# Two mixtures of experts: tiles of one expert become tiles of two 64-row pieces with an expert each

**Trace summary.** How to read it: one execution, slowest core, us unless ns; L and a number is a source line. 1 busy time by engine, 2 the same in 40 slices (tenths; PEclk the granted TensorE clock), 3 DMA queues, 4 the chain that set the end, 5 groups by cost and what they waited for, 6 DMA issues and landing times.

```text
span 629.5 us, 9922 instructions
## 1 busy us (share of the span) xinstructions
PE 517.1 (82%) x3222; PEld 344.8 (55%) x3222; DVE 368.1 (58%) x857; ACT 248.2 (39%) x546; POOL 236.7 (38%) x240
## 2 busy tenths in 40 slices
PE   4987879997899958953979898745699999999970
PEld 3454546556588847632546455545366666666640
DVE  4559766644565445655767864489954445445433
ACT  1425536660233313300546565414244444444330
POOL 2223220010343461242403600140458777777650
PEclk9999979997799989965989999955699999999995
DMA  8887260058142441785525803640334454454446
GB/s 295 102 104 102 36 135 3 12 234 277 34 143 94 123 129 60 104 153 120 69 33 78 294 2 138 248 197 28 105 71 82 80 84 74 77 84 75 69 48 209
DMA packets 36658, 69.30 MB, mean 110 GB/s; under 512 B 7172, under 2 KB 29140, under 8 KB 35720
## 3 DMA queue, kind: packets, MB, share of 16 engines
q0 software_dynamic: 14832, 32.00, 28.2%
q1 hardware_dynamic: 21496, 36.69, 19.2%
q10 hardware_dynamic: 288, 0.05, 0.0%
HBM read 39.84 MB, written 16.01 MB: 89 GB/s over the span
## 4 chain that ended last, share of the span: by engine, by line
PE 63%; DMA 14%; DVE 11%; issue 5%; ACT 3%; POOL 3%; SPq 1%; POOLq 0%; ACTq 0%; DVEq 0%
PE bank L1853 16%; PE bank L1874 9%; PE bank L1679 5%; PE bank L1649 5%; DMA big<-mT 4%; PE bank L1629 4%; PE bank L1571 3%; PE bank L1593 3%; DVE mx L1131 3%; PE bank L1835 2%; PE bank L1797 2%; PE bank L1862 2%; PE bank L1850 2%; POOL ptm L628 2%; PE bank L1632 2%
## 5 line engine op out<-in xcount | busy, mean ns | idle before, releaser
L1131 DVE TENSOR_REDUCE mx<-bank 128x4 f32<-128x512 f32 (+2 forms) x96 | 98.0, 1041 | 42.3 <-PE bank L1632 41.7
L830 ACT ACTIVATE ptm<-bank 128x512 f32<-128x512 f32 x160 | 92.9, 597 | 59.6 <-PE bank L1652 56.8
L1853 PE MATMUL bank<-big,ptm 128*128 x308 | 115.9, 499 | 0.0
L696 POOL DMA_INDIRECT ptm<-token_rows,token x77 | 76.4, 992 | 88.9 <-DVE token L1359 44.1
L706 POOL DMA_INDIRECT sums<-ptm,token x47 | 74.2, 1580 | 30.9 <-ACT ptm L909 28.3
L463 POOL DMA_DIRECT2D big<-parts x72 | 39.0, 548 | 109.3 <-PE bank L1652 40.4
L1874 PE MATMUL bank<-big,ptm 128*128 (+1 forms) x308 | 79.9, 381 | 0.0
L1649 PE MATMUL bank<-big 98*128 98x128 bf16 (+3 forms) x256 | 67.3, 307 | 15.3 <-DMA big<-mT 10.9
L1629 PE MATMUL bank<-big 96*128 96x128 bf16 (+3 forms) x256 | 64.7, 320 | 12.2 <-DMA big<-parts 6.8
L1853 PEld LDWEIGHTS bank<-big,ptm 128*128 128x128 f32 x308 | 55.3, 196 | 26.2 <-issue 23.5
L1453 DVE TENSOR_SCALAR tok<-bank 128x256 f32<-128x256 f32 x47 | 20.0, 425 | 75.2 <-PE bank L1853 73.2
(11 more groups left out here) (180 smaller groups left out, 851.7 us busy)
## 6 DMA issues: line engine op xcount, KB each, us to landing
big<-parts POOLq DMA_DIRECT2D x72, 128.0 KB, 6.0
big<-in_moe_dram SPq DMA_DIRECT2D x1, 6144.0 KB, 19.3
big<-in_moe_dram POOLq DMA_DIRECT2D x1, 4096.0 KB, 13.2
results<-ptm SPq DMA_DIRECT2D x30, 128.0 KB, 1.7
big<-in_moe_dram SPq DMA_DIRECT2D x1, 3456.0 KB, 12.0
big<-parts SPq DMA_DIRECT2D x24, 128.0 KB, 5.7
modbc<-modulation_rows SPq DMA_DIRECT2D x2, 1024.0 KB, 4.6
big<-in_moe_dram SPq DMA_DIRECT2D x1, 2048.0 KB, 7.8
```

What stands on the lines that cost most here:

```text
L696: nc.gpsimd.indirect_dma_start(out=xt[:, i % 4, :], out_offset=None, in_=(halves[i // PART] if l == 0 else tokens_dram)[:, :], in_offset=b ...
L830: nc.scalar.activation(dst, src, ACT.Exp).then_inc(b_exp[l], 1)
L1131: nc.vector.tensor_reduce(mx[:, g % 2, :].rearrange("p (j i) -> p j i", j=HG)[:, j0:j0 + n, i], a_view(c), AX.X, ALU.max).then_inc(a_max[l ...
L1853: last = nc.tensor.matmul(dst, xtT[:, off % 2, k, :], moe_w1(l, k, e), start=False, stop=(k == KD - 1))
```

**Starting point.**

| | before |
|---|---|
| time, median of 3 runs | 634.42 us (633.58 to 636.45) |
| the profiled execution: time, span | 631.48 us, 629.5 us |
| busy over the span: PE, VectorE, ScalarE, GpSimd | 82%, 58%, 39%, 38% |
| in 500 to 540 us (layer 1's mixture): PE, VectorE, ScalarE, GpSimd | 40.00, 19.21, 17.32, 30.53 us |
| granted TensorE clock in that stretch | 1.00 of full speed |
| in 450 to 460 us (its start): PE busy, granted clock | 9.99 us, 0.71 |

**Reference program.**

```python
def _L0_ffn_ref(x, gate_w, gate_b, bias, w1, b1, w2, b2):       # E, TOP_K, H = 8, 2, 176
    scores = xf @ gate_w.T + gate_b + bias
    top_scores, top_idx = jax.lax.top_k(scores, TOP_K)
    gates = jax.nn.softmax(top_scores, axis=-1)
    h = jax.nn.silu(jnp.einsum('td,ehd->teh', xf, w1) + b1)
    y = jnp.einsum('teh,edh->ted', h, w2) + b2
    ...
def _L1_ffn_ref(x, norm_w, gate_w, gate_b, w1, b1, w2, b2):     # E, TOP_K, I = 16, 4, 256
    ...
    h = jnp.einsum('mh,eoh->emo', t, w1) + b1[:, None, :]
    a = jnp.minimum(h[..., ::2], LIMIT)
    b = jnp.clip(h[..., 1::2], -LIMIT, LIMIT)
    act = a * jax.nn.sigmoid(ALPHA * a) * (b + 1.0)
    y = jnp.einsum('emi,edi->emd', act, w2) + b2[:, None, :]
    ...
```

**Change tried.** A tile now consists of two pieces of 64 places, each piece with an expert of its own. Lists of experts are padded to 64 and not to 128, so the fixed number of tiles falls from 30 to 24 in layer 0 and from 47 to 40 in layer 1. Each product becomes two, one per half of the output's 128 partitions. The first piece takes its weights where they lie; the second piece's w1 is copied by VectorE, and its w2 by ScalarE, into one of two fixed places in turn. Each bias matmul also becomes two, over rows that mark the piece's expert. GpSimd no longer clears the rows of biases. The loops of layer 1 on VectorE and ScalarE are unrolled.

```diff
-PART = (S * TOPK[0] - EXPERTS[0]) // P + EXPERTS[0]
-SLOTS_T = [B * PART, (T * TOPK[1] - EXPERTS[1]) // P + EXPERTS[1]]
+PIECE = P // 2
+PART = ((S * TOPK[0] - EXPERTS[0]) // PIECE + EXPERTS[0] + 1) // 2
+SLOTS_T = [B * PART, ((T * TOPK[1] - EXPERTS[1]) // PIECE + EXPERTS[1] + 1) // 2]
...
+                def act_last(i):
...
+                    if i >= 2:
+                        act.wait_ge(y_ps[l], i - 1)
+                    e = second_expert(l, i, mybir.EngineType.Activation)
+                    nc.scalar.activation(second_w2[l][:, i % 2, :], moe_last(l, e), ACT.Copy).then_inc(last_copied, 1)
...
+                def dve_first(i):
...
+                    if i >= 2:
+                        dve.wait_ge(h_ps[l], i - 1)
+                    e = second_expert(l, i, mybir.EngineType.DVE)
+                    nc.vector.tensor_copy(second_w1[l][:, i % 2, :], moe_first(l, e)).then_inc(first_copied, 1)
...
+                    elif 0 <= off - 1 < n:
                         dve_gate(ii, off - 1)
+                    if off == 0:
+                        dve_first(0)
+                    if off + 1 < n:
+                        dve_first(off + 1)
...
-                    nc.tensor.matmul(dst, ones_b[0:BIAS_ROWS, :], moe_bias(l, 0, HB[l], e), start=True, stop=False)
+                    for a in range(2):
+                        nc.tensor.matmul(dst[a * PIECE:(a + 1) * PIECE, :], rows_of_piece(l, 2 * i + a), moe_bias(l, 0, HB[l]), start=True, stop=False)
                     pe.wait_ge(xT_sb[l], i + 1)
+                    pe.wait_ge(first_copied, l * SLOTS_T[0] + i + 1)
                     for k in range(KD):
-                        last = nc.tensor.matmul(dst, xtT[:, off % 2, k, :], moe_w1(l, k, e), start=False, stop=(k == KD - 1))
+                        nc.tensor.matmul(dst[0:PIECE, :], xtT[:, off % 2, k, 0:PIECE], moe_w1(l, k, e), start=False, stop=(k == KD - 1))
+                        last = nc.tensor.matmul(dst[PIECE:P, :], xtT[:, off % 2, k, PIECE:P],
+                                                second_w1[l][:, i % 2, k * HB[l]:(k + 1) * HB[l]], start=False, stop=(k == KD - 1))
...
+                    pe.wait_ge(last_copied, l * SLOTS_T[0] + i + 1)
                     for k in range(2):
-                        last = nc.tensor.matmul(dst, hidT[0:HK[l], off % 2, k, :], moe_w2(l, k, e), start=False, stop=(k == 1))
+                        nc.tensor.matmul(dst[0:PIECE, :], hidT[0:HK[l], off % 2, k, 0:PIECE], moe_w2(l, k, e), start=False, stop=(k == 1))
+                        last = nc.tensor.matmul(dst[PIECE:P, :], hidT[0:HK[l], off % 2, k, PIECE:P],
+                                                second_w2[l][:, i % 2, k * D:(k + 1) * D], start=False, stop=(k == 1))
```

More of the change, by code:

```diff
@@ L46 @@
 HK = [88, 128]
-BIAS_ROWS = 96
+BIAS_ROWS = [3 * n for n in EXPERTS]
 HALF = 256
@@ L55 @@
 TURNS = KD * B
-UNROLL = 4
-STEADY = 7
 LAG = 7
@@ L131, in build_kernel @@
         picked_at = [NT * TOPK[0] * EXPERTS[0], NT * 4 * 16]
-        picked_in = [feat_flat[:, at:at + w] for at, w in zip(picked_at, (128, 48 * 16))]
+        picked_in = [feat_flat[:, at:at + w] for at, w in zip(picked_at, (256, 48 * 16))]
         chosen = sb("chosen", [P, NT * 16], BF16)
@@ L150, in build_kernel @@
         weight = sb("weight", [P, MT[1]])
-        tef = sb("tef", [1, 48])
+        expert_lane = sb("expert_lane", [P, 2])
+        lane_i = sb("lane_i", [P, 2], I32)
+        te_second = sb("te_second", [1, SLOTS_T[1], 1], I32)
         te = sb("te", [1, MT[1] + 4, 2], I32)
@@ L173, in build_kernel @@
         zeros = sb("zeros", [P, D])
-        brows_f = ptm[0:BIAS_ROWS, 0:16 * BROW[1] // 2]
-        brows = ptm[:, 0:16 * BROW[1] // 2].bitcast(BF16)
+        brows = ptm[:, 0:BROW[1] // 2].bitcast(BF16)
         o = 16 * BROW[1] // 2
@@ L187, in build_kernel @@
         assert o <= 2 * HG * PTW
+        at = BROW[1] // 2
+        wqkv_flat = wqkv[:, :, :].rearrange("p k c -> p (k c)")
+        second_w1 = [ptm[:, at:at + 2 * KD * HB[0]].rearrange("p (r c) -> p r c", r=2),
+                     feat_flat[:, 0:2 * KD * HB[1]].rearrange("p (r c) -> p r c", r=2)]
+        at += 2 * KD * HB[0]
+        tef = ptm[0:BIAS_ROWS[1], at:at + 2 * SLOTS_T[1]]
+        at += 2 * SLOTS_T[1]
+        piece_rows = ptm[0:BIAS_ROWS[1], at:at + SLOTS_T[1]].bitcast(BF16)
+        assert at + SLOTS_T[1] <= 1792
+        at = half - 2048
+        second_w2 = [big[0:HK[0], at:at + 4 * D].rearrange("p (r c) -> p r c", r=2),
+                     wqkv_flat[0:HK[1], 0:4 * D].rearrange("p (r c) -> p r c", r=2)]
         ga_ = qkf[:, 0:2, 0:D]
@@ L262, in build_kernel @@
         ld_small = sem("ld_small")
-        gates_scaled = sem("gates_scaled")
+        scaled_by_pool = sem("scaled_by_pool")
         ld_bias = sem("ld_bias")
@@ L300, in build_kernel @@
         wo_scaled = sem("wo_scaled")
-        bo_added = sem("bo_added")
         gate_ps = sems("gate_ps")
@@ L310, in build_kernel @@
         brows_ready = sem("brows_ready")
-        brows_zero = sem("brows_zero")
+        first_copied = sem("first_copied")
+        last_copied = sem("last_copied")
         rows_stored = sem("rows_stored")
@@ L352, in moe_w2, with moe_bias, rows_of_piece, moe_first @@
             return v[0:HK[l], bass.ds(e, 1), lo:lo + D].rearrange("p a b -> p (a b)")
-        def moe_bias(l, lo, hi, e):
-            v = brows[0:BIAS_ROWS, 0:EXPERTS[l] * BROW[l]].rearrange("p (e c) -> p e c", e=EXPERTS[l])
-            return v[:, bass.ds(e, 1), lo:hi].rearrange("p a b -> p (a b)")
+        def moe_bias(l, lo, hi):
+            return brows[0:BIAS_ROWS[l], lo:hi]
+        def rows_of_piece(l, j):
+            return piece_rows[0:BIAS_ROWS[l], j:j + 1].broadcast_to([BIAS_ROWS[l], PIECE])
+        def moe_first(l, e):
+            v = big[:, 0:EXPERTS[l] * WROW[l]].rearrange("p (e c) -> p e c", e=EXPERTS[l])
+            return v[:, bass.ds(e, 1), 0:KD * HB[l]].rearrange("p a b -> p (a b)")
+        def moe_last(l, e):
+            v = big[:, 0:EXPERTS[l] * WROW[l]].rearrange("p (e c) -> p e c", e=EXPERTS[l])
+            return v[0:HK[l], bass.ds(e, 1), KD * HB[l]:WROW[l]].rearrange("p a b -> p (a b)")
+        def second_expert(l, i, engine):
+            _, found = nc.values_load_multi_w_load_instructions(
+                te_second[0:1, i, :], engines=[engine], min_val=0, max_val=EXPERTS[l] - 1,
+                skip_runtime_bounds_check_because="a sum of zeros and ones, held to at most the last expert")
+            return found[0]
         A_CHUNKS = [(0, 0, 4), (1, 0, 4), (2, 0, 2), (2, 2, 2), (3, 0, 2), (3, 2, 2)]
@@ L428, in build_kernel @@
         SIDES_FIRST = 4
-        FILL_STEPS = [12, 13, 15, 16]
+        FILL_STEPS = [12, 13, 14, 15]
         def qkf_slot(m):
@@ L542, in lay_bias_rows @@
                     sp.wait_ge(bparts_ready, l + 1)
-                    sp.wait_ge(brows_zero, l + 1)
+                    sp.wait_ge(pv_ps[l], NG - 1)
                     for r in range(3):
-                        nc.sync.dma_start(
-                            brows[r:r + 1, 0:EXPERTS[l] * BROW[l]].rearrange("p (e c) -> p e c", e=EXPERTS[l]),
-                            bparts[0:EXPERTS[l], r, 0:BROW[l]]).then_inc(brows_ready, 16)
+                        nc.sync.dma_start(brows[r * EXPERTS[l]:(r + 1) * EXPERTS[l], 0:BROW[l]],
+                                          bparts[0:EXPERTS[l], r, 0:BROW[l]]).then_inc(brows_ready, 16)
                 def store_rows(b):
@@ L580, in _ @@
                             keep_rows(1)
-                        if i == SLOTS_T[0] - 4:
+                        if i == PART + 10:
                             spread_unit(sp, nc.sync, 1, 0, (0,), spread[0])
@@ L662, in _ @@
                     nc.gpsimd.tensor_tensor(gw[:, 1, :, :], gw[:, 1, :, :], norm_col[:, :].unsqueeze(2).broadcast_to([P, KD, 16]),
-                                            ALU.mult).then_inc(gates_scaled, 1)
+                                            ALU.mult).then_inc(scaled_by_pool, 1)
                     pool.wait_ge(parts_ready[1], 8)
@@ L671, in _ @@
                                                       tmp[:, b, :].unsqueeze(1).broadcast_to([P, TB, D]), ALU.add)
[L672 to L675, removed]
+                    ins.then_inc(scaled_by_pool, 1)
                 if l == 0:
                     inverse_root(0, 1, 0)
-                    pool.wait_ge(pv_ps[0], NG - 1)
-                    clear_bias_rows()
                 else:
@@ L686, in _ @@
                         nc.gpsimd.tensor_tensor(rstd[:, c], vareps[:, c], neghalf[:, c], ALU.pow).then_inc(rms_out, 1)
[L687 to L691, removed]
                 def gather(i):
@@ L726, in _ @@
                                 gather_result(n)
-                        if i == PART + 13:
-                            inverse_root(1, 0, 0)
                         gather(i)
+                    inverse_root(1, 0, 0)
                     continue
@@ L909, in act_y @@
```

(94 more changed lines are left out.)

**After the run.** The edit cost 7.6% of the run time.

The changed kernel takes 683.0 us (median of 4 runs, 682.01 to 685.16) against 635.21 us (with a fourth run of the kernel before, the median of 4): a ratio of 1.076 (95% interval 1.072 to 1.080), 48 us slower. The profiled execution has a span of 681.4 us against 629.5 us.

What follows compares the result with a forecast made beforehand. TensorE was taken to bound both mixtures where they run steadily. From 634.4 us, minus 12.7 and 23.5 for fewer tiles, plus 5 for layer 1's later start and 3 for GpSimd, gave 606 us, range 597 to 627.

Steps and rivals of the forecast that it cites:

- Fewer tiles: Both mixtures: 6 tiles fewer in layer 0 save 12.7 us, 7 fewer in layer 1 save 23.5 us.
- the 3 us allowed for GpSimd: GpSimd needs 3.2 us per tile, so contention with the copies could make it the limit; 3 us added.
- This needs the two halves to run side by side: TensorE, both mixtures: each product becomes two with as many moving columns; two strips of 64 expected to run together.
- The attention's strips of 32 columns: Evidence for side by side: eight 512-column instructions pass in 0.86 us there, while four of w1's take 1.72 us.
- a tile still takes as long: Condition of the savings: TensorE's step per tile stays 2.12 us in layer 0 and 3.35 us in layer 1.
- The copies off TensorE's path: Layer 1: VectorE's 1.6 us per tile plus at most 1.23 us of copy fits into 3.35; ScalarE has more room.
- The later start of layer 1: Layer 1's first copies queue behind the work on x, delaying the first w1 products; with larger expert tables, 5 us.
- The rival that was named: Halves run one after the other: w1 adds 1.7 us to each of 40 tiles, w2 half that; near 720 us; slower 0.12.

Runs made afterwards that it cites:

- one shape throughout: Changed kernel with bias matmuls padded to 96 rows and both transposes as pairs of plain matmuls on 64-wide strips: 630.05 us against 634.80.

**Why the prediction was wrong.**

**Main cause.** The prediction was 606 us, the time 683.0 us. The change makes TensorE alternate between matmuls on strips of its array of different shapes (rows x columns: transposes 128 x 128, biases 48 or 24 x 64, products 128 or 88 x 64), six changes in each tile, and TensorE loses 0.11 to 0.15 us at each. In layer 1 this lengthens a tile's step from 3.35 to 4.17 us: 40 x 0.82 = 33 us, more than the 23.5 us that seven fewer tiles save. In layer 0 the step would have gone from 2.12 to 2.90 us (its length where the clock was brought back by added work), but with so much lost time the granted clock stayed at 1.2 GHz for 100 us, and the step took 5.1 us; that mixture alone became 35 us longer. Giving the bias matmuls the shape of the products beside them, which removes two changes of six, took the time from 683.0 to 629.75 us: 40 us of it in layer 0, where the clock came back, and 12 us in layer 1.

**Fewer tiles: right.** Expected were 12.7 us from layer 0 and 23.5 us from layer 1, if a tile kept its step. With the new tiles, the copies and whole 128-wide products (the second piece's expert left out), the mixtures were 13.2 and 23.3 us shorter and the kernel took 603.87 us. That this lies so near the forecast of 606 is in part luck: the 3 us allowed for GpSimd were not spent, and about as much went unforeseen into attention and routing.

**"This needs the two halves to run side by side": right, and not enough.** They start together and each second half ends 0.01 us after its first. The attention's strips of 32 columns were good evidence for that. The step that failed is the one from there to "a tile still takes as long". It priced the products and left out the entry into each stage. The attention's rows were taken inside one stage of one shape. An entry stood right behind them in the trace of the kernel before (chain of waits):

```profile
326.19 0.86 PE bank L1679 x8
327.05 0.27 PE bank L1649
...
327.49 0.17 PE bank L1629
```

The last two are matmuls of 384 columns each; the first of them follows the 32-column strips and takes 0.10 us more.

**That the shape is what costs** was shown without any halves: in the kernel before, 48 rows in place of 96 in the bias matmuls alone, fewer by rows of zeros, made the step 3.94 us and the kernel 672.41 us. Products that were not touched became 0.19 us longer because the matmul ahead of them had another shape. With one shape throughout, the entries vanished. Where the time goes can be read from TensorE's weight loads (timeline; the transposes of layer 1's hidden rows, first in the kernel before, then in the changed one):

```profile
532.66 0.14 PEld L1862 LDWEIGHTS bank<-consts,ptm 128*128 128x128 f32 x1 [0.24 <-issue]
533.09 0.38 PE L1862 MATMUL bank<-consts,ptm 128*128 128x128 f32 x2
...
544.79 0.20 PEld L1921 LDWEIGHTS bank<-consts,ptm 128*128 128x128 f32 x2 [0.81 <-issue]
544.80 0.44 PE L1921 MATMUL bank<-consts,ptm 128*128 128x128 f32 x2
```

Before, the stage's first weight load starts 0.43 us ahead of its matmul, beside the products still running; after, both start together. With one shape throughout the load is ahead again by 0.42 us. What a change costs is close to the length of that load: 0.10 us for a load of 0.09 (the 48-row bias in the kernel before), 0.15 for 0.14 (transposes and half products), 0.19 for 0.19 (the whole products behind a 48-row bias). So the loss reads as a weight load that is no longer hidden; no run varied the load alone. The Trainium skill, "TensorEngine Tiling (Array Packing)", section Tiling Modes (Key Properties), says that changing the tiling mode, and not just the tile, drains TensorE. The traces agree in that no weight load of the new shape starts ahead of its matmul, and they add the price, which the page does not give.

**The clock was taken as given.** The prediction used layer 0's 2.12 us, which is a step at full clock, without asking whether the new step would keep it. It did not: granted were 1.00 from 170 to 180 us and 0.50 from 190 to 290. That the lost time, and not the form of the products, holds it down is shown from two sides, with the half products in place in both: two useless matmuls per step, so more work, gave 1.00 from 190 to 270 us and 661.06 us in place of 683.0; padded biases, so fewer changes, gave 0.95 from 190 to 230 us. The Trainium skill, "TensorE: Matmul & The Clock Gate", Part 1 (The HAM clock gate), says of this clock that "the default state is throttled, and activity releases the throttle". The trace agrees, with one caution: the profile's busy column read 40.00 of 40 us in that stretch, since the records of successive matmuls overlap (634 ns each for w2's, started 0.42 us apart) and so cover the lost time.

**The copies off TensorE's path: right, with GpSimd closer to the limit than it looks.** VectorE's copy took 0.69 us and ScalarE's 0.63, and TensorE kept its 3.35 us beside them when the products were whole. The 3 us set aside for contention on GpSimd were not spent. In the changed kernel, with its long step, its two instructions per tile stayed as they were (1.59 and 0.99 us). But in the run with whole products the adding took 1.74 us on average in place of 1.58; with the gather's 1.00 us and two gaps of 0.30 that is 3.34 us per tile, all of TensorE's step of 3.35. At full pace GpSimd has no room left; what made the adding longer was not tested.

**The later start of layer 1: right.** The forecast was 5 us. VectorE's work on x has to end before its first copies (timeline; start us, us, engine, line, and in brackets the idle time and its releaser):

```profile
490.34 1.22 DVE L1469 TENSOR_TENSOR x<-x,tok 128x1024 f32<-128x1024 f32 x1
492.26 1.29 DVE L1518 COPY feat<-big 128x1024 f32 x2 [0.70 <-DVE x L1469]
493.21 1.11 PE L1910 MATMUL bank<-big,ptm 128*64 x1 [4.62 <-DVE feat L1518]
```

From the first gather to the first w1 product it took 10.16 us (483.05 to 493.21) against 5.25 before. The other 3 us by which attention and routing grew were not traced further; the run with whole products grew there as well (by 8.6 us in all, against 7.9).

**The rival that was named** (the halves run one after the other, near 720 us) did not happen: the time ended on its side by another way. Its sum was also low: by the prediction's own prices 40 x 2.6 us and 24 x 0.9 us come on top of 606, some 730 us.

**What to carry to other kernels.**

Count the changes of a matmul's rows-by-columns shape in a loop, not only its columns: here each cost 0.10 to 0.19 us, where a whole 512-column bias matmul takes 0.22, and padding a small matmul with zero rows until it behaved like its neighbours (96 rows were enough beside 128) was worth 53 us. When a change thins out TensorE's work, ask whether the granted clock will stay, and read the clock stage by stage: a step priced at full clock can cost 1.8 times that (5.11 against 2.90 us). The length of the first instruction of each stage in the chain of waits shows lost time that the busy share hides.

**What the runs showed of the hardware that was not expected.**

- A matmul with fewer rows can make a loop slower: 48 rows for 96 cost 0.58 us per step in layer 1, spread over the bias itself (0.10 us) and the product behind it (0.19 us).
- Adding 24 x 0.87 = 21 us of useless matmuls made a kernel 22 us faster, since the granted clock of the stretch rose from 0.50 to 1.00.
- Not every loop with changes of shape lost its clock: with four changes per step layer 0 had 1.00 from 170 to 230 us in the kernel before with 48 rows and 0.95 from 190 to 230 in the changed one with padded biases; with six it had 0.50, and with six and two useless matmuls 1.00.
- A change of shape cost about as much as the first weight load behind it (0.10 for 0.09, 0.15 for 0.14, 0.19 for 0.19 us), since that load then starts with its matmul and not ahead of it.
